# Decoder kernel: values of batch 1 projected whole, a query part in halves a step sooner, and two bias adds put behind batch 0's key rows

**Trace summary.** The page is one execution under the profiler, slowest core; times in us unless marked ns, Lnnn a source line. Parts: engine busy times, 40 slices in busy tenths (PEclk is TensorE's granted clock), DMA queues, the critical chain, the costliest instruction groups (busy, mean ns, idle before and its releaser), DMA issues.

```text
span 859.8 us, 22670 instructions
## 1 busy us (share of the span) xinstructions
PE 825.5 (96%) x9312; PEld 683.3 (79%) x9312; DVE 578.5 (67%) x1515; ACT 431.0 (50%) x1105; POOL 260.7 (30%) x310
## 2 busy tenths in 40 slices
PE   6999999999999999999998998999999999999996
PEld 6888887675547787777777787989998899889983
DVE  5665755677886676677776546884677567756776
ACT  4453444558763343465555445444653475347532
POOL 1221313559976532112222567710000100010001
PEclk9999999999999999999999998999999999999998
DMA  9311001313220200000000122320000010000001
GB/s 310 132 38 29 16 21 28 105 53 87 72 61 26 74 21 8 21 24 23 18 19 18 31 61 88 101 61 26 1 2 2 2 50 2 2 2 25 2 2 50
DMA packets 20998, 36.77 MB, mean 43 GB/s; under 512 B 3200, under 2 KB 7424, under 8 KB 20640
## 3 DMA queue, kind: packets, MB, share of 16 engines
q1 hardware_dynamic: 20800, 35.20, 13.4%
q10 hardware_dynamic: 96, 0.13, 0.1%
HBM read 30.86 MB, written 2.10 MB: 38 GB/s over the span
## 4 chain that ended last, share of the span: by engine, by line
PE 80%; DVE 10%; ACT 4%; issue 2%; POOL 2%; DMA 1%; SPq 1%; ACTq 0%; POOLq 0%; DVEq 0%
PE bank L827 17%; PE bank L829 16%; PE bank L828 16%; PE bank L987 6%; PE bank L1261 6%; PE bank L1008 3%; PE bank L1125 2%; DVE tank L2554 2%; PE bank L957 2%; PE bank L992 2%; PE bank L1112 1%; DVE tank L2564 1%; DVE tank L2334 1%; PE bank L1280 1%; PE bank L846 1%
## 5 line engine op out<-in xcount | busy, mean ns | idle before, releaser
L827 PE MATMUL bank<-wr,hTl 128*128 128x512 f32 (+4 forms) x400 | 154.8, 387 | 1.3 <-issue 0.8
L829 PE MATMUL bank<-wr,hTh 128*128 128x512 f32 (+4 forms) x400 | 148.2, 371 | 0.0
L828 PE MATMUL bank<-wr,hTh 128*128 128x512 f32 (+4 forms) x400 | 147.9, 370 | 0.0
L1564 ACT ACTIVATE pT<-bank 128x512 f32<-128x512 f32 x128 | 70.0, 605 | 97.5 <-PE bank L957 97.5
L2334 DVE TENSOR_REDUCE tank<-bank 128x4 f32<-128x512 f32 x128 | 82.1, 684 | 42.6 <-PE bank L957 42.6
L827 PEld LDWEIGHTS bank<-wr,hTl 128*128 128x128 f32 (+1 forms) x400 | 75.1, 188 | 18.5 <-issue 5.5
L829 PEld LDWEIGHTS bank<-wr,hTh 128*128 128x128 f32 (+1 forms) x400 | 75.2, 188 | 12.2
L828 PEld LDWEIGHTS bank<-wr,hTh 128*128 128x128 f32 (+1 forms) x400 | 75.3, 188 | 11.0 <-issue 1.0
L827 PE MATMUL bank<-hTh,wr 128*128 128x256 f32 (+1 forms) x272 | 82.0, 302 | 0.2 <-DVE hTl L2525 0.2
L828 PE MATMUL bank<-hTl,wr 128*128 128x256 f32 (+1 forms) x272 | 81.2, 298 | 0.0
L829 PE MATMUL bank<-hTh,wr 128*128 128x256 f32 (+1 forms) x272 | 81.1, 298 | 0.0
(11 more groups left out here) (254 smaller groups left out, 2007.2 us busy)
## 6 DMA issues: line engine op xcount, KB each, us to landing
raw<-w_qkv_dram SPq DMA_DIRECT2D x12, 256.0 KB, 2.8
raw<-w_xq_dram SPq DMA_DIRECT2D x16, 192.0 KB, 2.4
raw<-w_xo_dram SPq DMA_DIRECT2D x12, 256.0 KB, 2.8
cin<-xT_dram SPq DMA_DIRECT2D x8, 256.0 KB, 3.3
x_all<-x_dram SPq DMA_DIRECT2D x8, 256.0 KB, 7.3
cin<-ctx_dram SPq DMA_DIRECT2D x8, 256.0 KB, 3.0
cin<-ctxT_dram SPq DMA_DIRECT2D x8, 256.0 KB, 2.9
out_dram<-x_all SPq DMA_DIRECT2D x8, 256.0 KB, 2.0
```

What stands on the lines that cost most here:

```text
L827: mm(dst, lhs[1], rhs[0], start=start, stop=False)
L828: mm(dst, lhs[0], rhs[1], start=False, stop=False)
L829: return mm(dst, lhs[0], rhs[0], start=False, stop=stop)
L1564: av(pT[e][:, 2 * rows + n, :], t_bank[n][:, :], ACT.Exp).then_inc(exp_ready, 1)
```

**Old kernel.**

| | before |
|---|---|
| time, median of 3 | 859.44 us (859.24 to 859.60) |
| the profiled execution: time, span | 861.57 us, 859.8 us |
| TensorE busy (matmul) | 825.5 us, 96% of the span |
| VectorE, ScalarE, GpSimd busy | 67%, 50%, 30% |
| chain that ended last: TensorE, VectorE, ScalarE | 80%, 10%, 4% |
| granted TensorE clock, mean | 0.992 |

**Reference program.**

```python
def _L0_attn_ref(x, Wq, bq, Wk, bk, Wv, bv, Wo, bo):      # 32 heads of 16 features
    q = (x @ Wq.T + bq).reshape(b, l, h, hd).transpose(0, 2, 1, 3)
    k = (x @ Wk.T + bk).reshape(b, l, h, hd).transpose(0, 2, 1, 3)
    v = (x @ Wv.T + bv).reshape(b, l, h, hd).transpose(0, 2, 1, 3)
    scores = jnp.einsum('bhqd,bhkd->bhqk', q, k) / math.sqrt(hd)
    scores = jnp.where(causal, scores, -jnp.inf)
    out = jnp.einsum('bhqk,bhkd->bhqd', jax.nn.softmax(scores, axis=-1), v)
    return out.transpose(0, 2, 1, 3).reshape(b, l, d) @ Wo.T + bo

x = _layernorm(x + _L0_attn_ref(x, ...), axis=-1)
...    # autocorrelation with the context, mixture of experts; in layer 1 self attention, cross attention, mixture
```

**Patch.** In the first layer, batch 1's values are projected whole in step 6; before, their halves came behind steps 6 and 7. Batch 0's values are projected whole, too, in step 5, where they were two halves in a row. The first query part of the third pair, whole in step 9 before, is done in halves behind steps 8 and 9. The rows of x of batches 4 and 5 are split into high and low parts in steps 6 and 7 (before, 7 and 8). GpSimd's add of the output bias to batch 0 waits for batch 0's key rows, and as GpSimd works in order, batch 1's add and all that follows come behind it.

```diff
@@ first_layer_step
             elif kind == "v":
-                now, n, limit = r == 2 if at_end else not even and r in (1, 3), b - (r == 1), B
+                now, n, limit = r == 2 if at_end else not even and r in (1, 2 if b == 1 else 3), b - (r == 1), B
             elif kind == "x":
-                now, n, limit = b > 0 and r == (0 if even else 3), b + 3, B
+                now, n, limit = b > 2 and r == (0 if even else 3) or b == 1 and r > 1, b + 3 + (b == 1 and r == 3), B
@@ projected (TensorE)
                 bank_taken(u)
+                if l == 0:
+                    pe.wait_ge(w0_ready, W0_TILES + 2)
@@ TensorE
-            def half_of_values(b, e):
-
-                u = m_uses[0, "v", b]
-                if e == 0:
-                    bank_taken(u)
-                    pe.wait_ge(w0_ready, W0_TILES + 2)
-                at = slice(e * D // 2, (e + 1) * D // 2)
-                for k in range(KT):
-                    ins = mm3(m_bank[u % 2][:, at], pair(x_place(0, b), ALL, k), pair(w_qkv0[2], ALL, k, at), k == 0, k == KT - 1)
-                if e == 1:
-                    ins.then_inc(m_full[u % 2], 1)
@@ attention_step (TensorE)
-                if of_step(l, i, "v") is not None and (l, i) not in ((0, 5), (0, 7)):
+                if of_step(l, i, "v") is not None:
                     projected(l, "v", of_step(l, i, "v"))
...
-                    if of_step(l, i, kind) is not None and of_step(l, i, kind) > 1:
+                    if of_step(l, i, kind) is not None and of_step(l, i, kind) > 1 and (n, of_step(l, i, kind)) != (0, 2):
                         part_of_pair(n, of_step(l, i, kind))
@@ TensorE's order
             attention_step(0, 5)
-            half_of_values(0, 0)
-            half_of_values(0, 1)
             attention_step(0, 6)
-            half_of_values(1, 0)
             attention_step(0, 7)
-            half_of_values(1, 1)
-            for i in range(8, DRAIN):
+            attention_step(0, 8)
+            part_of_pair(0, 2, (0,))
+            attention_step(0, 9)
+            part_of_pair(0, 2, (1,))
+            for i in range(10, DRAIN):
                 attention_step(0, i)
@@ add_bias (GpSimd)
+                if b == 0:
+                    pool.wait_ge(qk_rows, batch(0, 0, 2, 2))
                 if b < SLOTS:
                     pool.wait_ge(x_loaded[b], 32 if b == 0 else 16)
```

**Effect.** About level: a run takes 0.19% less time than it did.

| | before | changed |
|---|---|---|
| time, median of 12 each | 859.33 us | 857.68 us |
| ratio, 95% interval | | 0.9981 [0.9973, 0.9990] |
| the profiled execution: time, span | 861.57 us, 859.8 us | 858.02 us, 856.2 us |
| TensorE busy | 825.5 us | 823.4 us |
| granted TensorE clock, mean | 0.992 | 0.996 |

The kernel became 1.65 us faster, 0.19% (0.10 to 0.27%). The two spans differ by 3.6 us, more than twice that; where most of the rest comes from is told further down.

The account below looks back on a forecast made before the run. The prediction took TensorE to set the pace, 96% busy, so the gain is the idle time filled less that opened: steps -0.95, start -0.7, wider matmuls -0.1, sum -1.75 us, giving 857.7 us, range 856.9 to 859.1.

Parts of the forecast that it names:

- The steps: First attention, steps 6 to 9: the new order of TensorE's work gains, +1.52 - 1.2 + 0.25 - 1.52 = -0.95 us.
- +1.5 behind step 6: TensorE behind step 6: a half of values, 1.52 us long, moves there from behind step 7, +1.52 us.
- -1.2 behind step 7: TensorE behind step 7: free at 51.34 us without its half of values, but waiting for step 7's maxima until about 51.7, -1.2.
- +0.25 behind step 8: TensorE behind step 8: half of the query part fills the idle 1.28 us and needs 0.2 to 0.3 us more.
- -1.5 behind step 9: TensorE behind step 9: a half of the query part less, -1.52 us.
- The start: Step 0's scores: key rows no longer held by GpSimd's adds end 1.0 us sooner, TensorE uses its idle 0.73: -0.7 us.
- The wider matmuls: Values of batches 0 and 1: fewer, wider matmuls save 0.1 us, an estimate without a profile row.
- The way to slower that was feared: Postponed adds hold maxima of steps 0 and 1 by 1.0 us each, batch 5's split late: about 860.3 us; slower 0.06.
- Batch 5's rows: Rows for the query part behind step 8: they come a step sooner and should be there in time.
- That a lead would last: Rest of the kernel: the -1.75 us should last to the end, as TensorE is 96% busy.
- above or below 0.2%: Whole kernel: faster by over 0.2% (1.72 us) given 0.48, within 0.2% given 0.46.

**Why the prediction was right, and where a term was off.**

The main cause of the 1.65 us is the new order of TensorE's work in steps 6 to 10 of the first attention: batch 1's values whole in step 6, batch 5's rows a step sooner, and a query part in halves behind steps 8 and 9. In the kernel before TensorE stood still for 1.28 us between steps 8 and 9, having nothing to do until VectorE had the maxima; now half of that query part lies there. With this order alone the kernel took 857.54 us against 859.04 us (1.3 us by the ratio of the timed runs, 0.3 to 2.1), and in the traces it reaches step 10 0.89 us sooner. Which of the three moves could be left out was tried for one case only: with the query part moved alone step 10 came 2.99 us later.

Point by point:

- The steps were forecast at -0.95 us, as +1.5 behind step 6, -1.2 behind step 7, +0.25 behind step 8 and -1.5 behind step 9. The traces show +1.34, -1.12, +0.23 and -1.37, with +0.03 from before step 6 together -0.89. The forecast took 1.52 us for each half of a piece of work wherever it lies. From the start of a piece to what stands behind it, batch 1's values in two places took 1.61 + 1.52 = 3.13 us and in one 2.96, and the query part in one place took 2.94 us and in two 1.58 + 1.57 = 3.15. Also there is a new wait of 0.27 us ahead of step 8, since TensorE without its half of values is ready before step 7's maxima are. So 1.28 - 0.27 + 0.17 - 0.21 = 0.97 us, of which 0.08 isn't accounted for.
- The start was forecast at -0.7 us from the 0.73 us that TensorE waited for a key row that a bias add of GpSimd held off. The mechanism is shown: with the adds behind the key rows no row is long, and from VectorE's bias on the key projection to the first maxima it is 3.86 us in the trace, 4.66 before. But the term was mis-sized, because it was read from one execution and taken for all. When the adds start depends on when a load lands (20.66 to 22.33 us in four traces of kernels that leave the first add free), when the key rows start depends on when TensorE has done the key projection (their bias came at 19.65 to 21.54 us over the eight traces), and the cost depends on how the two meet: 0.8 us in the kernel before as profiled and 0.5, 0.25 and 0.0 us in the three others (4.66, 4.33, 4.10 and 3.84 us to the maxima, against 3.85 us undisturbed; the one with 4.33 us had only its first add free). The mean of these four is 0.4 us. With the adds' wait alone the kernel took 858.78 us against 859.04 us, 0.3 us less, and the interval, 0.9987 to 1.0007, holds zero.
- The wider matmuls were put at -0.1 us without a row. With the values in halves at the same places step 10 came 0.03 us later: worth nothing.
- The way to slower that was feared, the postponed adds holding off the maxima, didn't come: the maxima of step 0 lay within the adds (24.24 us, in adds from 23.36 us for 2.51 us) and took 1.29 us for two as before. Batch 5's rows were ready 0.6 us ahead of the query part (52.38 + 0.69 = 53.07 against 53.68 us).
- That a lead would last holds up to the end of the second attention: its last maxima start at 475.56 us, 1.89 us ahead of the kernel before, of 1.96 us at step 10. These 1.96 us are 0.89 of the steps, 0.80 of the adds and 0.27 us that was there before either. Of the 0.27 us, 0.13 are TensorE's first matmul (7.20 against 7.33 us); the rest is that its matmuls of 256 columns went from one every 0.21 us to one every 0.12 us one matmul earlier. Both change from execution to execution.
- By their timed runs the two parts are 1.3 and 0.3 us, 1.6 together, and the whole is 1.65 us; that is closer than an uncertainty of 0.7 to 0.9 us on each ratio can promise. The forecast was 857.7 us and the measured time 857.68 us; so near it comes by chance, as in the timed runs the start's term of 0.7 came to 0.3 and the steps' of 0.95 to 1.3. Whether the gain lies above or below 0.2%, to which the forecast gave nearly equal chances, the interval of 0.10 to 0.27% leaves open.

The two profiled spans differ by 3.6 us, not 1.65. From the last maxima of the second attention to the last of ScalarE's exponentials in the cross attention the kernel before took 352.4 us and the changed one 351.1 us, with the same work. These 1.3 us are there by 540 us: from the first to the fifth of VectorE's maxima in the cross attention it is 17.8 us before and 16.6 us changed, and to the last of them 306.9 and 305.6 us. They go with the granted clock around 530 us: the kernel before, then the changed one (columns: stretch, length, busy time of PE, PEld, DVE, ACT and POOL with counts, clock, DMA share, GB/s).

```profile
530.00:532.00 2.00, 0.66 (x4) 0.42 (x4) 2.00 (x4) 0.77 (x2) 0.85 (x1) 0.90 0.53 147
532.00:534.00 2.00, 1.42 (x28) 1.32 (x32) 2.00 (x4) 0.33 (x1) 1.91 (x3) 0.50 0.37 119
534.00:536.00 2.00, 2.00 (x45) 1.84 (x41) 0.31 (x2) 0.56 (x2) 1.92 (x2) 0.50 0.38 113
536.00:538.00 2.00, 2.00 (x39) 1.52 (x29) 0.84 (x2) 0.22 (x2) 1.20 (x3) 0.50 0.37 114
538.00:540.00 2.00, 2.00 (x16) 2.00 (x17) 1.40 (x3) 0.48 (x1) 1.92 (x3) 0.89 0.03 9
```

```profile
530.00:532.00 2.00, 1.53 (x42) 1.53 (x45) 2.00 (x4) 0.22 (x1) 1.86 (x3) 0.79 0.34 113
532.00:534.00 2.00, 2.00 (x46) 2.00 (x40) 1.09 (x3) 0.78 (x2) 1.92 (x3) 0.50 0.39 104
534.00:536.00 2.00, 2.00 (x33) 1.80 (x26) 0.87 (x2) 0.48 (x1) 1.10 (x3) 0.86 0.35 122
```

In both TensorE had idled much of the time just before (busy for 1.84 us between 528 and 532 us in the kernel before, for 1.96 us between 526 and 530 us in the changed one) while VectorE worked nearly without a break, and then ran at 1.2 GHz for a while, longer in the kernel before. Over eight traces of this case the way from the second attention's last maxima to the last exponentials took 350.7 to 352.5 us. The kernels with the old order of steps lie at 352.4, 352.5, 350.8 and 351.4 us, those with the new one at 351.1, 351.3 and 350.7 us, and the one with the query part alone at 351.9 us. The two longest are those with the lowest clock from 520 to 560 us (0.91); but one with 1.00 throughout took 351.4 us, so the clock isn't all of it. The old order has short ones too, so I take it for a matter of the execution; as no trace of the new order is over 351.3 us, an influence of the order isn't excluded. The remaining 0.4 us of the 3.6 lie behind the cross attention's exponentials and were not followed.

**What to carry to other kernels.**

A gap in the bounding engine is worth filling only if what fills it has its inputs there in time: the query part moved alone cost 3 us, and with the values and rows moved forward as well the new order won 0.9. What is won is the gap less the new gap that the moved work leaves where it was, here 1.28 less 0.27 us, and a piece of work that is split between two places takes longer than in one, here by 0.2 us. And a wait that hangs on when a load lands must be read from more than one execution before it goes into a sum at its full length.

**What the runs showed of the hardware.**

- In these traces a GpSimd add of two operands in SBUF and a VectorE operation of that kind exclude each other, and the one that started first goes through. A key row that found an add under way ended 0.54 us after the add's end: 22.08 + 1.74 against 20.76 + 2.52 in the kernel before, and 21.05 + 1.44 against 20.66 + 1.29 with only the second add put behind the key rows. With the first key row 0.1 us ahead of the add, the row took its 0.74 us and the adds 3.47 us instead of 2.51. The maxima, which read PSUM, took their 1.29 us for two during the adds in the changed kernel. The Trainium skill, "SBUF — State Buffer", section "SBUF: two separate sides", has VectorE's operations with two SBUF inputs and GpSimd's that read SBUF share one pair of ports as an exclusive lock that the first to start holds for the whole instruction; these traces agree, though a held row took only 0.54 us from the add's end, where an unhindered one takes 0.74.
- With the query part moved alone, an idle time of TensorE of 2.42 us was followed by a granted clock of 0.50 (1.2 GHz) from 58 to 60 us and 0.73 from 60 to 62 us, where one of 1.28 us at the same place was not (the granted clock stays 1.00 through 60 us in the kernel before). The Trainium skill, "TensorE: Matmul & The Clock Gate", section "What's actually happening", says that the clock follows how busy TensorE has lately been; these two traces agree.
